# Thirteen weight loads and roundings set earlier in the last batch, and reciprocal roots computed on VectorE

**Trace summary.** One profiled execution on the slowest core, in us unless ns is written; L12 is line 12 of the kernel. 1 busy time (PEld: TensorE's weight loads), 2 busy tenths in 40 slices (PEclk: granted clock), 3 DMA queues, 4 the chain that ended last, 5 costly groups with the idle time before them and its releaser, 6 DMA issues.

```text
span 694.3 us, 14912 instructions
## 1 busy us (share of the span) xinstructions
PE 578.3 (83%) x5245; PEld 426.6 (61%) x5246; DVE 421.5 (61%) x952; ACT 354.3 (51%) x682; POOL 227.7 (33%) x234
## 2 busy tenths in 40 slices
PE   3775999989999899999998786112499999999992
PEld 2441365556666566665666465112399999999992
DVE  2476726765398653887787135996155555555551
ACT  2441167657756747667588843341144444444441
POOL 3000151002500016000054500499455555555542
PEclk9795589989999999999999897555599999999997
DMA  7029002500063110440460201840023333333321
GB/s 235 4 103 141 2 2 92 146 13 2 2 174 74 29 31 1 143 106 27 113 162 18 71 18 45 242 123 0 30 48 53 53 52 53 53 53 52 54 38 18
DMA packets 41790, 46.52 MB, mean 67 GB/s; under 512 B 8084, under 2 KB 36229, under 8 KB 41738
## 3 DMA queue, kind: packets, MB, share of 16 engines
q1 hardware_dynamic: 33344, 35.11, 19.7%
q0 software_dynamic: 8064, 9.64, 8.5%
q10 hardware_dynamic: 330, 1.07, 0.4%
HBM read 31.27 MB, written 14.19 MB: 65 GB/s over the span
## 4 chain that ended last, share of the span: by engine, by line
PE 61%; DMA 9%; POOL 6%; DVE 6%; ACT 6%; SPq 6%; issue 4%; ACTq 0%; POOLq 0%; DVEq 0%
PE rings L913 11%; PE psS L913 9%; PE psO L1144 8%; PE psO L1038 8%; PE psS L1023 7%; PE rings L994 7%; POOL wts L698 6%; DMA out<-yb,row 5%; SPq L623 4%; PE rings L1130 3%; DVE mx L1281 2%; PE rings L1053 2%; DMA parts_transposed<-partsT 1%; PE rings L918 1%; PE psO L1044 1%
## 5 line engine op out<-in xcount | busy, mean ns | idle before, releaser
L839 ACT ACTIVATE pr<-psS 128x732 f32<-128x732 f32 x180 | 136.8, 781 | 57.5 <-PE psS L1023 55.3
L1281 DVE TENSOR_REDUCE mx<-rings 128x1 f32<-128x512 f32 x192 | 124.0, 683 | 49.6 <-PE rings L994 48.8
L994 PE MATMUL rings<-kst,qst 96*128 96x512 bf16 (+3 forms) x480 | 108.2, 330 | 14.3 <-DMA kst<-parts_transposed 12.1
L698 POOL TENSOR_TENSOR wts<-wts 128x256 fp32r<-128x256 f32 (+1 forms) x48 | 48.2, 1031 | 134.9 <-ACT wts L868 134.1
L744 POOL DMA_INDIRECT out<-yb,row x42 | 66.4, 1582 | 69.1 <-ACT yb L887 55.8
L1023 PE MATMUL psS<-qst,kst 100*128 100x183 bf16 x720 | 87.8, 251 | 1.2 <-DMA qst<-mrow 1.1
L1038 PE MATMUL psO<-pr,val 128*32 128x183 f32 x1440 | 80.0, 332 | 3.9 <-ACT oT L847 3.4
L1144 PE MATMUL psO<-wts,hTh 128*128 x252 | 81.3, 372 | 1.3 <-DVE hTl L1446 1.3
L712 POOL CAST qk_parts<-qk 128x384 bf16<-128x384 f32 (+1 forms) x15 | 7.5, 501 | 221.0 <-ACT qk L810 140.9
L913 PE MATMUL psS<-wts,xh 128*128 x252 | 75.9, 356 | 1.1 <-DVE xl L1440 1.1
L881 ACT ACTIVATE hTh<-rings 128x384 fp32r<-128x384 f32 x84 | 36.7, 489 | 76.5 <-PE rings L1130 76.5
(11 more groups left out here) (170 smaller groups left out, 983.7 us busy)
## 6 DMA issues: line engine op xcount, KB each, us to landing
parts_transposed<-partsT SPq DMA_DIRECT2D x4, 1440.0 KB, 5.1
kst<-parts_transposed SPq DMA_DIRECT2D x72, 80.0 KB, 3.1
qst<-parts_transposed SPq DMA_DIRECT2D x72, 68.6 KB, 2.8
wts<-in_w SPq DMA_DIRECT2D x8, 576.0 KB, 10.3
wts<-in_w SPq DMA_DIRECT2D x8, 384.0 KB, 6.2
wts<-in_w SPq DMA_DIRECT2D x16, 192.0 KB, 7.3
rows<-in_txt SPq DMA_DIRECT2D x4, 384.0 KB, 7.7
out<-rows SPq DMA_DIRECT2D x16, 96.0 KB
```

What stands on the lines that cost most here:

```text
L698: ins = pool.tensor_tensor(low[at_part], low[at_part].bitcast(F32), high[at_part], ALU.subtract)
L839: act.activation(pr[:, n % PB], psS[:, n % 2, :, 0:2 * QC], ACT.Exp, scale=HD ** -0.5).then_inc(s_exp, 1)
L994: ins = pe.matmul(bank(s + (0,))[r:r + n, c:c + k1 - k0], qst[sl][0:KQ, h, t * P:t * P + n], kst[sl][0:KQ, h, k0:k1], start=True, stop=True)
L1281: ins = dve.tensor_reduce(mx[0:n, g % 2, t, j:j + 1], bank(s + (0,))[0:n, :], AX, ALU.max)
```

**Old kernel.**

| what | value |
|---|---|
| median of three timed executions | 693.09 us |
| profiled execution, whole | 696.07 us |
| span of the profile | 694.3 us |
| PE busy | 578.3 us (83%) |
| DVE busy | 421.5 us (61%) |
| ACT busy | 354.3 us (51%) |
| POOL busy | 227.7 us (33%) |
| ACT table loads at L755 and L757 | 12 of 1283 ns |

**Task.**

```python
h = concat(tokens(x) + pos, txt)                    # 4 x 549 x 192
z = (h - mean) / sqrt(var + 1e-5)
q, k, v = z @ w_qkv + b_qkv                         # 12 heads of 16
att = softmax(q k' / 4) v + softmax(q m' / 4) m     # m: 64 projected memory keys
h = h + att @ w_out + b_out
z = (h - mean) / sqrt(var + 1e-5)
probs = softmax(z @ router_w.T); top 2 of 8 experts, gate = their probabilities
h = h + sum over the two of gate * (gelu(z @ w1[e]) @ w2[e])   # 192 -> 768 -> 192
```

**Modification.** The 13 late loads move to the front of the tail of the list, right behind the last `score`, `value` and `keep`. Their roundings are dealt out among ACT's copies: one after each of the first four `attT` of the last batch, four after the fifth, one after each `ln2T` but the fourth, and two after the last. ACT no longer takes part in the reciprocal roots. DVE makes a first guess from the bits of the variance (shift right by one, subtract from a constant) and runs three Newton rounds of three instructions, in place of one round of four. The costs of `first` and `rstd` in the planner's model change with it.

```diff
+GUESS, NEWTON = float(0x5f3759df), 3
         elif kind == "first":
-            a = on("ACT", 3.2, on("DVE", 0.25))
-            at[("refined", 1)] = on("DVE", 0.9, a)
+            at[("refined", 1)] = on("DVE", 3.4)
...
         elif kind == "rstd":
-            at[s] = on("DVE", 0.9, on("ACT", 3.2, on("DVE", 0.25)))
+            at[s] = on("DVE", 3.4, when)
...
-    order += merge(B - 1) + gate(B - 1) + [("gates",)] + [("wload", k) for k in range(EARLY, len(CHUNKS))]
-    order += [("whi", k) for k in range(EARLY, len(CHUNKS))]
+    order += [("wload", k) for k in range(EARLY, len(CHUNKS))]
+    late = iter(range(EARLY, len(CHUNKS)))
+    take = lambda n: [("whi", k) for _, k in zip(range(n), late)]
+    for s in merge(B - 1) + gate(B - 1):
+        order.append(s)
+        tile = s[1] % TT
+        if s[0] == "attT":
+            order += take(1 if tile < TT - 1 else 4)
+        elif s[0] == "ln2T" and tile != TT - 2:
+            order += take(1 if tile < TT - 1 else 2)
+    order += [("gates",)]
...
-            def power(n0, n1, k):
-
-                act.wait_ge(s_var, k)
-                act.activation(lnv[:, n0:n1], ve[:, n0:n1], ACT.Ln).then_inc(s_achain, 1)
-                act.wait_ge(s_achain, k)
-                act.activation(r0[:, n0:n1], lnv[:, n0:n1], ACT.Exp, scale=-0.5).then_inc(s_r0, 1)
-
...
-                dve.wait_ge(s_r0, k)
-                link(dve.tensor_tensor(t, r, r, ALU.mult))
-                link(dve.tensor_tensor(t, t, v, ALU.mult))
-                link(dve.tensor_scalar(t, t, -0.5, 1.5, ALU.mult, ALU.add))
-                link(dve.tensor_tensor(rstd[:, n0:n1], t, r, ALU.mult))
+                link(dve.tensor_scalar(rn_i[:, n0:n1], ve[:, n0:n1].bitcast(I32), 1, None, ALU.arith_shift_right))
+                link(dve.tensor_scalar(r.bitcast(I32), rn_i[:, n0:n1], -1.0, GUESS, ALU.mult, ALU.add))
+                for k in range(NEWTON):
+                    link(dve.tensor_tensor(t, r, r, ALU.mult))
+                    link(dve.scalar_tensor_tensor(out=t, in0=t, scalar=-0.5, in1=v, op0=ALU.mult, op1=ALU.mult))
+                    link(dve.scalar_tensor_tensor(out=rstd[:, n0:n1] if k == NEWTON - 1 else r, in0=t, scalar=1.5, in1=r,
+                                                  op0=ALU.add, op1=ALU.mult))
```

More of the change, by code:

```diff
@@ L405, in build @@
         ve = sb("ve", [P, NT])
-        lnv = sb("lnv", [P, NT])
         r0 = sb("r0", [P, NT])
         rn = sb("rn", [P, NT])
+        rn_i = sb("rn_i", [P, NT], I32)
         rstd = sb("rstd", [P, NT])
@@ L507, in build @@
         s_chain = sem("s_chain")
-        s_achain = sem("s_achain")
         s_const = sem("s_const")
-        s_var, s_r0 = sem("s_var"), sem("s_r0")
         s_xn = sem("s_xn")
@@ L792, in _ @@
                 transposed_parts(("memT", x), x, MEM, KEYS - MEM)
-            power(0, TT, 1)
             for s in ORDER:
                 kind = s[0]
-                if kind == "first":
-                    power(TT, NT, 2)
-                elif kind in ("xT", "attT", "ln2T"):
+                if kind in ("xT", "attT", "ln2T"):
                     i = s[1]
@@ L868, in _ @@
                         act.activation(high, low.bitcast(F32), ACT.Copy).then_inc(s_whi, 1)
-                elif kind == "rstd":
-                    power(s[1] * TT, (s[1] + 1) * TT, s[1] + 3)
             def gelu(i, cur):
@@ L1181, in link, with refine @@
                 dve.wait_ge(s_chain, steps[0])
-            def refine(n0, n1, k):
+            def refine(n0, n1):
                 v, r, t = ve[:, n0:n1], r0[:, n0:n1], rn[:, n0:n1]
-                dve.wait_ge(s_r0, k)
-                link(dve.tensor_tensor(t, r, r, ALU.mult))
-                link(dve.tensor_tensor(t, t, v, ALU.mult))
-                link(dve.tensor_scalar(t, t, -0.5, 1.5, ALU.mult, ALU.add))
-                link(dve.tensor_tensor(rstd[:, n0:n1], t, r, ALU.mult))
+                link(dve.tensor_scalar(rn_i[:, n0:n1], ve[:, n0:n1].bitcast(I32), 1, None, ALU.arith_shift_right))
[5 more added lines that the diff above has]
+                                                  op0=ALU.add, op1=ALU.mult))
             def normalise(i):
@@ L1224, in variances @@
                 dve.wait_ge(s_chain, steps[0])
-                dve.tensor_scalar(ve[:, n0:n1], mv[:, n0:n1, 1], EPS, None, ALU.add).then_inc(s_var, 1)
+                link(dve.tensor_scalar(ve[:, n0:n1], mv[:, n0:n1, 1], EPS, None, ALU.add))
             drained(dve, ("mem", 0))
@@ L1239, in _ @@
             variances(0, TT)
-            refine(0, TT, 1)
+            refine(0, TT)
             dve.wait_ge(ld_txt, 16 * (B - 1))
@@ L1255, in _ @@
                     variances(TT, NT)
-                    refine(TT, NT, 2)
+                    refine(TT, NT)
                 elif kind == "ln1":
@@ L1320, in _ @@
                     variances(b * TT, (b + 1) * TT)
-                    refine(b * TT, (b + 1) * TT, b + 3)
+                    refine(b * TT, (b + 1) * TT)
                 elif kind == "ln2":
```

**After the run.** Faster: a run takes 3.9% less time than it did.

The changed kernel takes 667.93 us (median of 4 runs, 665.17 to 676.15), the kernel before, run beside it, 694.32 (4 runs, 692.03 to 697.21). The ratio is 0.9605, with an interval of 0.9548 to 0.9662: 26.4 us less, where the prediction said 18. The profiled executions took 668.17 and 696.07 us, with spans of 666.4 and 694.3. Of these 27.9 us, attention (up to the last `keep`) gave 11.9 (409.20 to 397.34), the tail (last `keep` to the first `up`) 15.3 (86.28 to 70.98), and the expert phase, which no edit touches, 0.7.

What follows compares the result with a forecast made beforehand. Between attention and the expert phase, POOL's 13 low parts, begun late behind late loads, were taken to set the end; 10.2 (tail) + 0.7 + 5.4 + 1.5 = 17.8 us off 696.07 gave 678.3, or 675 as a median; range 661 to 688.

Steps and rivals of the forecast that it cites:

- first rival: Tail: POOL costs DVE little, roots 2.4 us, selection 11, 22.5 us gained in the tail; 663 us; chance 0.20.
- second rival: Tail: DVE pays twice, tables no faster alone than beside POOL, tail loses 2.7 us; taken as 689 us; chance 0.13.
- roots: Tail, last batch: DVE's Newton steps each wait for a POOL instruction, 9 us; 2.4 us if POOL costs nothing.
- router: Tail, after the roots: 7.4 us before, plus 1.5 for exposed roundings and 0.7 for normalisations waiting for POOL; 9.6 us.
- selection and ranking: Tail, after the router: some nine two-input DVE instructions pay 0.5 us each to POOL; 15.3 us against 11.5 before.
- tables: Tail: DVE builds `hot`, `at`, `sel` in four rounds with POOL done; 12.7 us against 19.1 before.
- Landing ahead of the merge: Tail's start: first rounding waits for its load, landing at 415.1 us, so the second tile's copies start 2.2 us late.
- slower rival: Merge: ACT stops at roundings waiting for late landings, delaying copies and the whole tail; 697 us; chance 0.05.
- first roots: Early roots at 17.31 us: 3.14 us becomes 2.45 with POOL idle, on the path; 0.7 us gained.
- first maxima: Before the first maxima: planner's new order fills PE's wait for a load; 1.5 us gained, between -1.5 and 3.2.
- roots of the first three batches: Attention: PE's idle time at the roots comes back, 1.5, 1.5 and 2.4 us; sum 5.4.
- sign of being wrong: Attention, third batch's roots: PE still idle there by 4 us or more would speak against the forecast.

Runs made afterwards that it cites:

- e3: The changed kernel without POOL's low parts of the thirteen late pieces (work left out, semaphores stay); 662.45 us, ratio 0.9575.
- e2: The changed kernel with the thirteen late loads and roundings back at the end, so only the Newton roots and their planner order remain; 683.9 us, ratio 0.9894.
- e6: The changed kernel with the planner's old costs of the roots, so attention's stages stand in the order of before; 672.42 us, ratio 0.9684.
- a1: The changed kernel run once more, unaltered, beside other kernels on one chip; 668.62 us, ratio 0.962.
- e5: The changed kernel with the loads early but the thirteen roundings back behind the gates' exponentials; 680.44 us, ratio 0.9805.
- e7: The changed kernel with the last batch's root estimate and the expert selection's intermediates in PSUM; 665.23 us, ratio 0.9546.
- e1: The kernel before with only the thirteen late loads and roundings moved, roots still on ACT; 677.82 us, ratio 0.9822.

**Why the prediction was right, and where its sizes were off.**

The direction, the path and the new end were right: POOL finishes 30.6 us before the first `up`, `up` waits for DVE's split, and ACT has one table load left after the first. The 5.1 us by which the tail beat its forecast are spread over its terms. (The range, 661 to 688, was said to go from the first rival to the second; their own times were 663 and 689.) Forecast and measured step by step (us from the last `keep`; "no POOL" is e3, for its share):

| step of the tail | forecast | after | no POOL |
|---|---|---|---|
| last variances | 16.3 | 16.00 | 14.67 |
| roots | 9.0 | 7.34 | 2.40 |
| router | 9.6 | 8.67 | 8.18 |
| selection and ranking | 15.3 | 14.38 | 10.84 |
| tables | 12.7 | 11.91 | 11.91 |
| rest to the last gate | 12.1 | 11.52 | 11.53 |
| gate to `up` | 1.1 | 1.16 | 1.17 |
| sum | 76.1 | 70.98 | 60.70 |

- **Landing ahead of the merge.** Forecast 5.9 us after the issue, measured 4.05, so the second tile's copies start 5.12 us after `keep` instead of 4.92: the two microseconds charged to it were not there. That the variances were still late by about as much is an accident: POOL took 1.33 us from DVE in the merge, which the prediction had not charged.
- **Roots.** POOL does hold DVE up, by 4.9 us; the first rival (2.4) falls. That "each of the 11 instructions behind the variance waits" was too much: two fell in gaps, and the others took 0.57 to 0.92, not 0.7 to 0.96 each.
- **Router, selection, ranking.** 0.9 us too dear each. In the router stage 1.5 was charged for roundings and 0.7 for POOL; 0.7 and 0.5 were paid (7.45 us in e2, 8.18 in e3, 8.67 here). POOL, expected until 451 on a `keep` at 409 (41.8 us), was done after 40.4.
- **Tables.** The line through two small instructions (1.52, 0.60, 1.05 us) met 1.49, 0.59 and 1.03. The second rival, tables no faster alone, falls with `hot` at 1.49.
- **The slower rival.** ACT's waits for landings in the merge (0.35 and 1.76 us above) never reached DVE's chain; e3 and e2 agree on 14.67.

Attention gave 11.9 us instead of 7.6 between the two profiles: 3.8 until the first `keep`, 4.8 in the stretches with the roots of the first three batches, 3.05 in one stretch between them, and 0.2 that I did not place. The first roots, with each step at 0.17, take 2.42 us (16.65 to 19.07) where the earlier trace rows had 3.14: the forecast 0.7. But e6 has them too and reaches its first `keep` no earlier than before: alone they were worth nothing. **The term that failed is the first maxima**: forecast 1.5 by counting PE's moved work, measured about 3.9 (104.92 in e6 to 101.00) in an execution in which the clock rose 8 us earlier. The prediction had left the clock uncounted, and looked for it only at the roots. The stretches with the roots of the first three batches were 1.6, 0.9 and 2.4 us shorter (`keep` to `keep`, before against after), where 1.5, 1.5 and 2.4 were forecast; the windows answer to the earlier trace rows, first those of the changed kernel, then one of e2:

```profile
224.00:228.00 4.00, 3.99 (x59) 2.48 (x58) 3.66 (x15) 3.69 (x6) 0.00 (x0) 1.00 0.00 0
...
372.00:376.00 4.00, 2.93 (x44) 1.51 (x45) 3.66 (x11) 4.00 (x7) 3.38 (x5) 1.00 0.51 163
376.00:380.00 4.00, 1.33 (x24) 0.77 (x22) 3.83 (x7) 3.96 (x6) 3.84 (x6) 1.00 0.00 0
```

```profile
380.00:384.00 4.00, 4.00 (x38) 2.53 (x40) 0.45 (x2) 1.69 (x3) 0.00 (x0) 0.50 0.35 100
```

In the first batch PE's idle time is gone. In the third, where POOL works beside the roots, most of it stays: 3.74 us in the eight from 372, where before had 4.83 in the eight from 382. That is near the 4 us that the prediction named as a sign of being wrong.

So the 2.4 of the third batch agree by luck. From the 32nd `keep` to the last, before took 27.99 us and the changed kernel 25.60; but with the same stages a1 took 28.03, e2 to e5 27.99 to 28.61, and only e7 was as short (24.35). In e2 the clock fell to 0.50 behind the wait; in the changed kernel it was at 1.00 again from 384 on. The 1.6 of the first batch are mixed in the same way: its four blocks took 45.65 us before, 44.09 in the changed kernel, and 41.06 in e2, whose clock did not fall there. What the roots are worth is better read from e1 and e6: 4.8 us for the three batches together, forecast 5.4, again with one profile each.

Another 3.05 us lie between the sixth and the seventh `keep`: there the profile of before had a stretch at the lower clock, after a wait for a DMA of 1.09 us, where the changed kernel waited 0.71 and kept the higher one.

```profile
144.00:148.00 4.00, 4.00 (x35) 2.59 (x35) 1.29 (x2) 2.04 (x4) 0.00 (x0) 0.50 0.00 0
```

```profile
140.00:144.00 4.00, 3.99 (x71) 2.42 (x68) 2.56 (x7) 3.13 (x5) 0.00 (x0) 1.00 0.00 0
```

e1 has before's attention, with ACT's roots and the old order, and needed 10.37 us from `keep` to `keep` there, like the changed kernel (9.88) and unlike before (12.93); the changed kernel itself needed 12.08 in a1. So that part belongs, as far as these profiles can say, to the execution of before that was profiled, 1.8 us above the median of its four runs, and not to the change.

**What to carry to other kernels.**

When an engine off the path ends a stage, move what feeds it (here ACT's roundings, not only the loads) until its work is over before the other engine's large instructions begin, and charge its neighbour in the meantime: 10 us of 70 here. Where small dependent steps must run beside it, keep one of their operands in PSUM (the tail was 2.7 and 5.9 us shorter so; a gain of the whole kernel is not shown). And where a new order fills a wait of PE's in a stretch at half clock, look at the granted clock behind it: it may be worth more than the work moved, it is not granted every time, and a stretch of one profile can agree with a forecast through it alone.

**What the runs showed of the hardware that was not expected.**

- A DVE step of five columns with its operands in SBUF takes 0.53 to 0.92 us beside POOL's two-input instructions; with one operand in PSUM it takes 0.16 or 0.17 in the same place (7.34 against 2.74 us for the roots). The selection, with its intermediate tensors in PSUM, takes 4.95 us instead of 7.60.
- POOL is slowed too, beside DVE's large steps: six low parts (three of 128x384, three of 128x256) took 5.08 to 5.34 us beside DVE's small steps, and 9.62 beside the tables (e5).
- The same kernel in two profiles had its clock rise in the window from 80 us or only in that from 100, with the first `keep` at 101.0 or 108.5.
